# Two layers in one program, on one core: the opening of the first layer, with other places for the turning of the normalised tiles, for fills of constants and for the first group of ternary weights

## Chip, core and metric

One core of a Trainium2 chip runs one program. The metric is the device time of an execution in microseconds (us). Below, TensorE, VectorE, ScalarE and GpSimd are the computing engines (PE, DVE, ACT and POOL in the rows), SyncE (SP) only issues transfers. "L224" is line 224 of the kernel before.

## What is computed

The inputs are x (2 batches of 512 tokens, 256 wide) and the weights of two layers. A layer normalises x and adds an attention branch and a feed-forward branch to it.

```python
xn = _layernorm(x)
x = x + _L0_attn_ref(xn, ...) + _L0_ffn_ref(xn, ...)
xn = _layernorm(x)
x = x + _L1_attn_ref(xn, ...) + _L1_ffn_ref(xn, ...)
```

The first attention is a gated delta rule with 16 key heads and 32 value heads: xn goes through W_qkvz, a causal convolution of four taps and a recurrence. The gates of the recurrence come from a small product:

```python
ba = xn @ W_ba                     # 256 -> 64 columns
beta = sigmoid(b)
g = -exp(A_log) * softplus(a + dt_bias)   # then summed along time
```

The first feed-forward has ternary weights: in groups of 64, each weight becomes -1, 0 or 1 times the mean size of its group, in bf16. The second attention is a softmax attention with experts behind it, the second feed-forward has ternary weights with one threshold for a matrix.

## The kernel before

x lies as eight tiles of 128 tokens. The function `gdn` holds the first layer. For each engine it writes one instruction stream, merged from many small generators: each `yield` gives a due time, and `in_order` sorts all pieces of an engine by their due times. The due times come from the tables `AT`, `FIRST`, `FINAL`, `START` and `GROUPS`; so a number in `START` decides where in its engine's queue a piece stands, and nothing else. An engine works through its queue strictly in this order, and waits on semaphores for the other engines.

The opening (`prep`) does this. VectorE takes the statistics of the eight tiles (L213, L217), GpSimd the reciprocal root (L186), and VectorE normalises the tiles (L224). TensorE turns each tile with two transposes (L268) into one of two banks, and ScalarE copies them to `xT` (L305). Then TensorE turns the convolution weights (L274; VectorE copies them, L229), multiplies `xT` with W_ba (L281, signal `pba`), and begins head 0's projection (L519). The gates follow on VectorE and ScalarE: L234, L235; two exponentials; L238; a logarithm (L314); L241, L242, L243; a sigmoid (L316). TensorE then sums them along time (L286), turns them, VectorE splits them into three bf16 parts (`gp`, signal `pgp`), and SyncE sends these to memory and back as the rows `GL` and `GR`, from which TensorE makes the decay matrices of each head (L532).

Between these pieces stand others:

- GpSimd fills five buffers with constants (`pool_fill`, L1371 to L1375): `GL` and `GR` (needed for the rows), `blk`, `Tf` and `UB` (needed in head 0's triangular inverse), all with the signal `zero`.
- ScalarE casts the ternary weights to bf16, six groups of 1024 columns (L1147).
- VectorE finds each group's scale and two comparisons (`v_ternary`, L1169 to L1176), and GpSimd makes the ternary weights of them in four steps (`pool_ternary`, L1208 to L1214). TensorE turns a finished group (L1233).
- VectorE sums the sizes of the second layer's weights (`v_second`, L1183), which are loaded into the buffers that the casts have read.
- In head 0, GpSimd scales the decay matrices (L1092).

In the gates GpSimd is in its own first ternary group, whose four steps run from 37.76 to 46.37 us.

Of the kernel before, what the change touches and what calls it, by code (L numbers as in the profile page):

```python
# [9 lines left out]
ALU = mybir.AluOpType  # L10
# [3 lines left out]
P = 128  # L14
B, T, D = 2, 512, 256
KD = D // P
# [120 lines left out]

PREP = {"px": -B, "pwba": -1, "psmall": -3, "pcw": -1, "cwp": 1, "cwe": 1, "iota": 2, "const": 15, "pln": 4, "prs": 1, "pxTp": NT, "pxT": NT, "pba": 1, "pgate": 9, "pact": 4, "pgsum": 1, "pgT": 1, "pgp": 5, "pg_d": -6}  # L140


def constants(nc):
# [9 lines left out]
def prep(s, a, c, bank, m, wide, more, small, ints, rows):  # L153
# [34 lines left out]
    def on_vector(v):  # L188
        yield START["const"]
        v.wait_ge(*s["iota"]())  # L190
        ch = Chain(v, s["const"])
        ch.step(v.tensor_scalar(t[0][:, :], part[:, :], C - 1, None, ALU.bitwise_and))
        ch.step(v.tensor_tensor(c["ident"][:, :], part[:, :], col[:, :], ALU.is_equal))
        ch.step(v.tensor_copy(c["identb"][:, :], c["ident"][:, :]))
        ch.step(v.tensor_tensor(c["tri"][:, :], col[:, :], part[:, :], ALU.is_ge))
        ch.step(v.tensor_scalar(c["later"][:, :], c["tri"][:, :], 1.0, 1e30, ALU.subtract, ALU.mult))
        ch.step(v.memset(c["ones"][:, :], 1.0))
        ch.step(v.tensor_scalar(t[3][:, :], t[0][:, :], 4, None, ALU.logical_shift_right))
        ch.step(v.tensor_scalar(t[4][:, :], col[:, :], 4, None, ALU.logical_shift_right))
# [12 lines left out]
        for i in range(NT):  # L212
            ins = v.bn_stats(bn[:, i, :], xa[:, i, :])  # L213
        ins.then_inc(s["pln"].sem, 1)
        v.wait_ge(*s["pln"](0))
        for i in range(NT):
            ins = v.bn_aggr(mv[:, i, :], bn[:, i, :])  # L217
        ins.then_inc(s["pln"].sem, 1)
        v.wait_ge(*s["pln"](1))
        v.tensor_scalar(rs[:, 0:NT], mv[:, :, 1], LN_EPS, None, ALU.add).then_inc(s["pln"].sem, 1)  # L220
        yield START["xn"]
        v.wait_ge(*s["prs"]())
        for i in range(NT):
            ins = v.tensor_scalar(xn[:, i, :], xa[:, i, :], mv[:, i, 0:1], rs[:, i:i + 1], ALU.subtract, ALU.mult)  # L224
        ins.then_inc(s["pln"].sem, 1)

        yield START["cwe"]
        v.wait_ge(*s["cwp"]())
        v.tensor_copy(m["cwall"][:, :, :], bank[3][:, 0:256].rearrange("p (j h) -> p h j", j=4)).then_inc(s["cwe"].sem, 1)  # L229
        yield START["ba"]  # L230
        gate = Chain(v, s["pgate"])
        v.wait_ge(*s["pba"]())
        v.wait_ge(*s["psmall"]())
        gate.step(v.tensor_tensor(four(ta), ba[:, :, VR:2 * VR, :], heads(dtb), ALU.add))  # L234
        gate.step(v.scalar_tensor_tensor(tm[:, :], ta[:, :], -1.0, ta[:, :], ALU.mult, ALU.max))  # L235
        yield START["sp1"]
        v.wait_ge(*s["pact"](0))
        gate.step(v.tensor_scalar(tm[:, :], tm[:, :], 1.0, None, ALU.add))  # L238
        yield START["sp2"]
        v.wait_ge(*s["pact"](1))  # L240
        gate.step(v.scalar_tensor_tensor(sp_[:, :], ta[:, :], 0.0, sp_[:, :], ALU.max, ALU.add))  # L241
        gate.step(v.tensor_tensor(four(g), four(sp_), heads(alog), ALU.mult))  # L242
        gate.step(v.tensor_scalar(g[:, :], g[:, :], -1.0, None, ALU.mult))  # L243
        yield START["gc"]
        v.wait_ge(*s["pgsum"]())
        gate.step(v.tensor_copy(gc[:, :], bank[2][:, 0:W]))
        gate.step(v.tensor_tensor(tm[:, :], bank[2][:, W:2 * W], gc[:, :], ALU.subtract))
        parts = Chain(v, s["pgp"])
        yield START["gp"]
        v.wait_ge(*s["pgT"]())  # L250
        v.tensor_copy(gT[:, :], bank[3][:, 0:W])
        for i in range(3):
            parts.step(v.tensor_copy(gp[:, i, :], bank[3][:, 0:W] if i == 0 else gT[:, :]))
            if i < 2:
                parts.step(v.tensor_tensor(gT[:, :], gT[:, :], gp[:, i, :], ALU.subtract))
        yield START["neg"]
        v.wait_ge(*s["pact"](3))
        gate.step(v.tensor_scalar(tab[:, :, NEG_EG, :, :], tab[:, :, EG, :, :], -1.0, None, ALU.mult))

    def on_tensor(pe):  # L260
        yield START["xTp"]
        pe.wait_ge(*s["pln"](3))
        pe.wait_ge(*s["const"]())
        for n in range(NT):
            if n >= 2:
                pe.wait_ge(*s["pxT"](n - 2))
            for k in range(KD):
                ins = pe.transpose(bank[n % 2][:, k * P:(k + 1) * P], xn[:, n, k * P:(k + 1) * P], c["ident"][:, :])  # L268
            ins.then_inc(s["pxTp"].sem, 1)
        yield START["cwp"]  # L270
        pe.wait_ge(*s["pcw"]())
        pe.wait_ge(*s["const"]())
        for j in range(4):
            ins = pe.transpose(bank[3][:, j * 64:(j + 1) * 64], cwr[:, :, j], c["ident"][0:64, 0:64])  # L274
        ins.then_inc(s["cwp"].sem, 1)
        yield START["pba"]
        pe.wait_ge(*s["pxT"]())
        pe.wait_ge(*s["pwba"]())
        for n in range(NT):
            for k in range(KD):  # L280
                ins = pe.matmul(bank[2][:, n * 64:(n + 1) * 64], xT[:, k, n, :], wba[:, k, :], start=(k == 0), stop=(k == KD - 1))  # L281
        ins.then_inc(s["pba"].sem, 1)
        yield START["pgs"]
        pe.wait_ge(*s["pgate"](5))
        pe.wait_ge(*s["pact"](2))
# [82 lines left out]
    "Sd": 0.43, "osz": 8.28, "ssq": 0.98, "red": 2.0, "rn": 2.56, "ogn": 6.21, "oTp": 5.83, "oT": 9.53, "wout0": 9.74, "wout1": 9.76, "y": 16.57, "RECUR": 92.72, "STEP": 8.48, "OUT": 17.24,  # L368
}
START = {  # L370
    "x": -66.83, "iota": -52.86, "small": -53.83, "const": -55.72, "fill": -10.69, "tb": -73.57, "px": -47.59, "prs": -29.68, "xn": -31.74, "xTp": -33.02, "xT": -18.26, "pba": -9,
    "abeta": 0.1, "ba": -21.44, "asp": -2.4, "sp1": -1.48, "asp2": -0.37, "sp2": 1.52, "pgs": 3.32, "gc": 4, "pgT": 4.82, "gp": 4.99, "atab": 5.32, "neg": 7.42, "g_d": 10.1, "qin": -56.98,
    "qin2": -48.45, "qc": -30.87, "qr": 0.32, "qp": 3.32, "qt": 16.1, "qe": 16.24, "r1": -24.91, "q1s": 7.79, "q1t": 60.96, "q1c": 0.32, "q1p": 2.1, "q1tp": 3.49, "q1e": 2.83, "f0in": 72.01,
    "f0": 66.95, "f0y": 196.81, "fill1": 67.56, "cwp": -28.9, "cwe": -26.59,
# [3 lines left out]
def gdn(nc, a, c, pair, bank, sb, dram, m):  # L378
# [71 lines left out]
    def sp_rows(sp, k):  # L450
        yield at(k)["g"]
        if k:
            sp.wait_ge(*s["Ep"](3, k - 1))
        else:
            sp.wait_ge(*s["zero"](2))
            sp.wait_ge(*s["pg_d"]())
        sp.dma_start(GL[0:3, :, :], m["g_d"][:, k, :].rearrange("r (m t) -> r m t", t=P)).then_inc(s["gl"].sem, 16)
        sp.dma_start(GR[3:6, :, :], m["g_d"][:, k, :].rearrange("r (m t) -> r m t", t=P)).then_inc(s["gl"].sem, 16)
# [23 lines left out]
    def sp_blocks(sp, k):  # L482
# [4 lines left out]
        sp.wait_ge(*s["cm_out"](1, k))  # L487
        if k:
            sp.wait_ge(*s["sub"](17, k - 1))
        for q in range(8):  # L490
            rows = slice(q * 16, (q + 1) * 16)
            cols = slice(q % 4 * 16, (q % 4 + 1) * 16)
# [669 lines left out]
    def v_ternary(v):  # L1162
        ch = Chain(v, s["qthr"])
        for g in range(6):
            yield START["qr"] + GROUPS[g]
            v.wait_ge(*s["qcast"](g))
            if g >= 2:
                v.wait_ge(*pooled(g - 2))
# [1 line left out]
            ch.step(v.tensor_scalar(gsc[:, g % 2, :], gsum[:, g % 2, :], 1.0 / GR64, least, ALU.mult, ALU.max))  # L1170
            ch.step(v.tensor_scalar(gth[:, g % 2, :], gsc[:, g % 2, :], 0.5 + 2.0 ** -9, None, ALU.mult))
            ch.step(v.tensor_scalar(gnt[:, g % 2, :], gth[:, g % 2, :], -1.0, None, ALU.mult))
            yield START["qr"] + GROUPS[g] + 0.8
            v.tensor_tensor(in_groups(tern[g % 2]), in_groups(wb[g]), over_group(gth, g), ALU.is_gt)
            yield START["qr"] + GROUPS[g] + 1.6
            v.tensor_tensor(in_groups(low[g % 2]), in_groups(wb[g]), over_group(gnt, g), ALU.is_lt).then_inc(s["qcmp"].sem, 1)  # L1176

    def v_second(v):
# [23 lines left out]
    def pool_ternary(pool):  # L1202
        ch = Chain(pool, s["qpool"])
        for g in range(6):
            q, ra, w = tern[g % 2], low[g % 2], wb[g]
            yield START["qp"] + GROUPS[g]
            pool.wait_ge(*s["qcmp"](g))
            ch.step(pool.tensor_tensor(q, q, ra, ALU.subtract))  # L1208
            yield START["qp"] + GROUPS[g] + 2.0
            ch.step(pool.tensor_tensor(in_groups(q), in_groups(q), over_group(gsc, g), ALU.mult))  # L1210
            yield START["qp"] + GROUPS[g] + 4.0
            ch.step(pool.tensor_tensor(q, q, w, ALU.subtract))
            yield START["qp"] + GROUPS[g] + 6.0
            ch.step(pool.tensor_tensor(w, w, q, ALU.add))  # L1214

    pooled = lambda g: s["qpool"](4 * g + 3)
# [821 lines left out]
```

## Time and profile before

| | us |
|---|---|
| median of 3 runs | 1763.84 |
| lowest, highest | 1763.68, 1764.48 |
| the execution in the profile | 1767.7 |
| its span, first to last instruction | 1765.9 |

The profile comes from one execution. Its rows are read against its span; the 1.8 us around the span are not in the rows. TensorE is busy for 86% of the span, VectorE for 59%, ScalarE for 48%, GpSimd for 28%.

### The profile page before, as it was taken

How to read it: one execution, taken by the hardware profiler on the slowest of the kernel's cores; microseconds unless marked ns; L12 is line 12 of the kernel's file. 1: busy time of each engine (PE TensorE's matmuls, PEld its weight loads, DVE VectorE, ACT ScalarE, POOL GpSimd, SP SyncE). 2: the span in 40 equal slices, each digit the busy share in tenths (PEclk: the TensorE clock that was granted, in tenths of full speed). 3: DMA queues.
4: the chain of work that ended last, by engine and by line, in shares of the span. 5: the costliest groups of instructions: out<-in, count | busy, mean ns of one | idle time of the engine just before them, and what ended most of it. 6: DMA issues, size and time to landing. Idle time of an engine off the chain costs nothing. (4 is left out here: it accounts for less than half of the span.)

```text
span 1765.9 us, 35602 instructions
## 1 busy us (share of the span) xinstructions
PE 1520.0 (86%) x13996; PEld 1081.2 (61%) x13996; DVE 1048.3 (59%) x2150; ACT 846.0 (48%) x1662; POOL 488.8 (28%) x538
## 2 busy tenths in 40 slices
PE   2547989898998989989899998989799948888999
PEld 1325667676776767667676675767566733454855
DVE  6687675756667575675756767575623132664244
ACT  3334646556555554656555464564433105565210
POOL 3543232332322323232332222323224233110100
PEclk9758999999999999999999999999999979899999
DMA  5113020211101111011110101011200020000200
GB/s 184 42 46 87 8 43 17 46 32 17 28 18 36 38 23 40 8 33 28 22 50 11 40 20 22 26 23 28 79 13 0 1 67 1 2 1 19 54 0 24
DMA packets 142469, 56.39 MB, mean 32 GB/s; under 512 B 109760, under 2 KB 134976, under 8 KB 142048
## 3 DMA queue, kind: packets, MB, share of 16 engines
q1 hardware_dynamic: 132096, 46.10, 11.5%
q10 hardware_dynamic: 10208, 8.01, 1.4%
q8 instruction: 113, 1.85, 0.5%
q14 instruction: 52, 0.43, 0.1%
HBM read 37.11 MB, written 16.97 MB: 31 GB/s over the span
## 5 line engine op out<-in xcount | busy, mean ns | idle before, releaser
L1120 POOL TENSOR_TENSOR og<-og,sz 128x256 f32<-128x256 f32 x128 | 93.2, 728 | 607.5 <-DVE og L1063 378.3
L519 PE MATMUL banks<-wv,xT 128*128 128x512 f32 x256 | 127.3, 634 | 40.4 <-DVE Yv L910 32.8
L910 DVE SCALAR_TENSOR_TENSOR Yv<-banks,cwall,Yv 128x511 f32<-128x511 f32 (+2 forms) x192 | 131.7, 740 | 39.2 <-ACT Yv L751 38.6
L519 PE MATMUL banks<-wqk,xT 128*128 128x512 f32 x256 | 125.1, 615 | 1.0 <-DVE Yk L910 1.0
L1049 DVE TENSOR_TENSOR St<-Sd,banks 128x256 f32<-128x256 f32 x64 | 26.8, 419 | 166.2 <-PE banks L707 165.7
L729 PE MATMUL banks<-wo,oT 128*128 128x256 f32 x512 | 124.4, 385 | 0.8 <-ACT oT L902 0.8
L656 PE MATMUL banks<-wz,xT 128*128 128x256 f32 x512 | 123.2, 384 | 0.0
L897 ACT ACTIVATE junk<-og 128x512 f32<-128x512 f32 x64 | 40.3, 630 | 168.3 <-POOL og L1120 167.9
L702 PE MATMUL banks<-V,A 128*128 128x128 f32 x512 | 93.2, 308 | 19.5 <-ACT V L877 19.5
L656 PEld LDWEIGHTS banks<-wz,xT 128*128 128x128 f32 x512 | 98.3, 195 | 15.6 <-issue 2.1
L519 PEld LDWEIGHTS banks<-wv,xT 128*128 128x128 f32 x256 | 48.4, 202 | 92.7 <-issue 91.5
L729 PEld LDWEIGHTS banks<-wo,oT 128*128 128x128 f32 x512 | 92.6, 190 | 18.2 <-ACT oT L902 5.7
L1127 POOL TENSOR_TENSOR rn<-ss,c_half 128x4 f32<-128x4 f32 x64 | 64.5, 1009 | 126.9 <-DVE ss L1077 126.8
L702 PEld LDWEIGHTS banks<-V,A 128*128 128x128 f32 x512 | 73.9, 205 | 38.0 <-ACT V L877 32.9
L1768 DVE TENSOR_REDUCE mx<-banks 128x1 f32<-128x128 f32 (+3 forms) x128 | 58.3, 488 | 61.1 <-PE banks L1691 58.7
L1092 POOL TENSOR_TENSOR E<-E,nsk 128x1024 f32<-128x1024 f32 x32 | 60.6, 1898 | 119.5 <-DVE nsk L937 113.1
L877 ACT COPY V<-banks 128x256 f32<-128x256 f32 x128 | 47.5, 371 | 81.8 <-PE banks L689 80.5
L869 ACT ACTIVATE QS<-banks,tab 128x128 f32<-128x128 f32 x192 | 59.7, 362 | 39.1 <-DVE R L1042 38.7
L902 ACT ACTIVATE oT<-banks,nw 128x512 f32<-128x512 f32 x64 | 44.1, 690 | 59.0 <-PE banks L721 59.0
L814 ACT ACTIVATE vn<-banks,nrm 128x256 f32<-128x256 f32 x128 | 54.0, 479 | 38.0 <-PE banks L569 37.1
L1042 DVE SCALAR_TENSOR_TENSOR R<-banks,tab,vn 128x128 f32<-128x128 f32 x192 | 57.8, 342 | 23.5 <-PE banks L669 21.4
L519 PEld LDWEIGHTS banks<-wqk,xT 128*128 128x128 f32 x256 | 47.8, 198 | 38.3 <-issue 36.8
(350 smaller groups left out, 3666.6 us busy)
## 6 DMA issues: line engine op xcount, KB each, us to landing
cm_d<-CM SPq DMA_DIRECT2D x32, 256.0 KB, 3.9
wqk<-in_L_attn_W_qkvz SPq DMA_DIRECT2D x8, 512.0 KB, 4.6
wv<-in_L_attn_W_qkvz SPq DMA_DIRECT2D x8, 512.0 KB, 5.0
wz<-in_L_attn_W_qkvz SPq DMA_DIRECT2D x16, 256.0 KB, 2.9
wo<-in_L_attn_W_out SPq DMA_DIRECT2D x16, 256.0 KB, 3.1
blk<-cm_d SPq DMA_DIRECT2D x128, 16.0 KB, 1.8
t_d<-tb SPq DMA_DIRECT2D x16, 128.0 KB, 1.7
Td<-t_d SPq DMA_DIRECT2D x128, 16.0 KB, 1.9
```

The lines of the kernel that those rows point to most:

```text
L519: ins = pe.matmul(bank[b][:, :], xT[:, d, b * S + of_batch, :], w[:, d, :], start=(d == 0), stop=(d == KD - 1))
L656: ins = pe.matmul(bank[7][:, b * 256:(b + 1) * 256], xT[:, d, b * S + q, :], wz[:, d, :], start=(d == 0), stop=(d == KD - 1))
L702: ins = pe.matmul(pK[:, h * DH:(h + 1) * DH], A[k % 2][:, h, n, :], V0[b][:, h, :], start=True, stop=True)
L729: ins = pe.matmul(bank[7][:, b * D:(b + 1) * D], oT[:, b, h, :], wo[k % 2][:, h, :], start=(h == 0), stop=(h == VR - 1))
L814: ins = act.activation(vn[k % 2][:, n, :, :], bank[q % 2][:, b * 256:(b + 1) * 256].rearrange("p (h d) -> p h d", h=VR), ACT.Copy, scale=n ...
L869: ins = act.activation(QS[b][:, h, :], bank[4 + b][:, 256 + h * DH:256 + (h + 1) * DH], ACT.Copy, scale=tab[:, k, EG, h, n:n + 1])
L910: v.scalar_tensor_tensor(y, bank[b][:, 0:T - j], conv_w(k, t)[:, 3 - j:4 - j], y, ALU.mult, ALU.add).then_inc(s["tap"].sem, 1)
L1042: ins = v.scalar_tensor_tensor(R[b][:, h, :], pK[:, h * DH:(h + 1) * DH], tab[:, k, NEG_EG, h, n:n + 1], vn[k % 2][:, n, h, :], ALU.mult, ...
L1092: pool.tensor_tensor(E[:, h, :, :], E[:, h, :, :], nsk[:, h, :].unsqueeze(2).to_broadcast([P, NT, P]), ALU.mult).then_inc(s["nE"].sem, 1)
L1120: pool.tensor_tensor(og[:, n, :, :], og[:, n, :, :], sz[q % 2][:, b, :].rearrange("p (h d) -> p h d", h=VR), ALU.mult).then_inc(s["osz"].s ...
L1127: pool.tensor_tensor(rn[:, q, :, :], ss[:, q, :, :], c["neghalf"][:, 0:B * VR].rearrange("p (b h) -> p b h", b=B), ALU.pow).then_inc(s["rn ...
L1768: v.tensor_reduce(x[:, t, g:g + 1], top[i % 2][:, 0:(t + 1) * P], AX, ALU.max).then_inc(s["mx"].sem, 1)
```

## The change

- GpSimd's fills of `GL` and `GR` wait until all eight tiles are normalised (`fill` at -24.5); the fills of `blk`, `Tf` and `UB` come later in its queue (`fill2` at 14.0). The loads of the rows wait for the first two fills alone, those of `blk` for the third.
- Each normalised tile has its own signal. TensorE turns tile n when it is normalised, and behind tile n it multiplies tile n - 2 with W_ba. The product of all tiles so stands ahead of the convolution weights in TensorE's queue, and no longer behind them.
- VectorE's part of the first ternary group goes directly behind the normalisation (`q0r`). GpSimd's first two steps of it follow the fills of `GL` and `GR` (`q0p`). Its last two keep their due times and wait in addition for `pgp`, the gates' parts. The late fills stand between the third and the fourth step of the second group.

```diff
-PREP = {..., "pln": 4, ...}
+PREP = {..., "pln": 3 + NT, ...}
...
         for i in range(NT):
-            ins = v.tensor_scalar(xn[:, i, :], ..., ALU.subtract, ALU.mult)
-        ins.then_inc(s["pln"].sem, 1)
+            v.tensor_scalar(xn[:, i, :], ..., ALU.subtract, ALU.mult).then_inc(s["pln"].sem, 1)
...
         yield START["xTp"]
-        pe.wait_ge(*s["pln"](3))
         pe.wait_ge(*s["const"]())
-        for n in range(NT):
+        for n in range(NT + 2):
             if n >= 2:
                 pe.wait_ge(*s["pxT"](n - 2))
-            for k in range(KD):
-                ins = pe.transpose(bank[n % 2][:, k * P:(k + 1) * P], xn[:, n, k * P:(k + 1) * P], c["ident"][:, :])
-            ins.then_inc(s["pxTp"].sem, 1)
+            if n < NT:
+                pe.wait_ge(*s["pln"](3 + n))
+                for k in range(KD):
+                    ins = pe.transpose(bank[n % 2][:, k * P:(k + 1) * P], xn[:, n, k * P:(k + 1) * P], c["ident"][:, :])
+                ins.then_inc(s["pxTp"].sem, 1)
+            if n == 2:
+                pe.wait_ge(*s["pwba"]())
+            if n >= 2:
+                for k in range(KD):
+                    ins = pe.matmul(bank[2][:, (n - 2) * 64:(n - 1) * 64], xT[:, k, n - 2, :], wba[:, k, :], start=(k == 0), stop=(k == KD - 1))
+        ins.then_inc(s["pba"].sem, 1)
         yield START["cwp"]
...
-        yield START["pba"]
-        pe.wait_ge(*s["pxT"]())
-        pe.wait_ge(*s["pwba"]())
-        for n in range(NT):
-            for k in range(KD):
-                ins = pe.matmul(bank[2][:, n * 64:(n + 1) * 64], ...)
-        ins.then_inc(s["pba"].sem, 1)
...
-START: "fill": -10.69
+START: "fill": -24.5, "fill2": 14.0, "q0r": -31.0, "q0p": -24.0
...
 sp_rows, head 0
-            sp.wait_ge(*s["zero"](2))
+            sp.wait_ge(*s["zero"](1))
 sp_blocks, ahead of the loads of blk
         if k:
             sp.wait_ge(*s["sub"](17, k - 1))
+        else:
+            sp.wait_ge(*s["zero"](2))
...
 v_ternary
-            yield START["qr"] + GROUPS[g]
+            then = START["qr"] + GROUPS[g] if g else START["q0r"]
+            yield then
...
 pool_ternary
-            yield START["qp"] + GROUPS[g]
+            then = START["qp"] + GROUPS[g]
+            yield then if g else START["q0p"]
             pool.wait_ge(*s["qcmp"](g))
             ch.step(pool.tensor_tensor(q, q, ra, ALU.subtract))
-            yield START["qp"] + GROUPS[g] + 2.0
+            yield then + 2.0 if g else START["q0p"] + 2.0
             ch.step(pool.tensor_tensor(in_groups(q), in_groups(q), over_group(gsc, g), ALU.mult))
-            yield START["qp"] + GROUPS[g] + 4.0
+            yield then + 4.0
+            if g == 0:
+                pool.wait_ge(*s["pgp"](4))
             ch.step(pool.tensor_tensor(q, q, w, ALU.subtract))
...
 pool_fill
         yield START["fill"]
+        pool.wait_ge(*s["pln"]())
         pool.memset(GL[:, :, :], 1.0).then_inc(s["zero"].sem, 1)
         pool.memset(GR[:, :, :], -1.0).then_inc(s["zero"].sem, 1)
+        yield START["fill2"]
         pool.memset(blk[:, :], 0.0).then_inc(s["zero"].sem, 1)
         pool.memset(Tf[:, :, :], 0.0).then_inc(s["zero"].sem, 1)
         pool.memset(UB[0][:, :, :], 0.0).then_inc(s["zero"].sem, 1)
```

## Rows read from the trace of the kernel before

**Rows 1.** Busy time by stretches: us, busy us (instructions) by engine, TensorE's clock, transfers.
```profile
core 0: us, PE busy (x) PEld busy (x) DVE busy (x) ACT busy (x) POOL busy (x), PEclk, DMA share, GB/s
20.00:30.00 10.00, 8.09 (x50) 6.16 (x50) 3.98 (x8) 3.86 (x17) 0.13 (x1) 1.00 0.60 215
...
80.00:90.00 10.00, 3.45 (x25) 2.72 (x24) 9.83 (x11) 2.24 (x4) 9.78 (x6) 1.00 0.40 60
...
220.00:240.00 20.00, 19.28 (x128) 15.15 (x126) 12.61 (x28) 9.84 (x20) 7.68 (x7) 1.00 0.20 55
```

**Rows 2.** Timeline, 13 to 29 us: start, us, engine, line, operation, count [idle before].
```profile
13.36 8.21 DVE L224 TENSOR_SCALAR E<-yacc,mv,rs 128x256 f32<-128x256 f32 x8 [1.77 <-POOL rs L186]
...
18.20 1.93 POOL L1375 MEMSET UB<- 128x2048 f32 x1
18.43 1.99 ACT L1147 CAST UB<-og 128x1024 bf16<-128x1024 f32 x2 [0.57 <-DMA og<-in_L_ffn_w_proj]
...
21.62 4.50 PE L268 MATMUL banks<-c_ident,E 128*128 128x128 f32 x16 [21.62 <-DVE E L224]
22.35 0.86 ACT L305 COPY xT<-banks 128x128 f32<-128x128 f32 x4 [1.93 <-PE banks L268]
...
26.06 0.69 PE L274 MATMUL banks<-c_ident,t 64*128 64x64 f32 x4
...
26.78 0.42 DVE L229 COPY cwall<-banks 128x256 f32<-128x256 f32 x1 [5.22 <-PE banks L274]
28.01 2.35 DVE L1183 TENSOR_REDUCE q_s<-A 128x1 f32<-128x1024 f32 x2 [0.81 <-DMA vn<-in_L_ffn_w]
```

**Rows 3.** Timeline, 26 to 57 us, from the product to head 0's decay.
```profile
26.68 3.79 PE L281 MATMUL banks<-Td,xT 128*128 128x64 f32 x32
...
30.30 3.65 PE L519 MATMUL banks<-wqk,xT 128*128 128x512 f32 x8
...
32.53 0.41 DVE L234 TENSOR_TENSOR CM<-banks,Td 128x256 f32<-128x256 f32 x1
...
33.44 1.22 DVE L1169 TENSOR_REDUCE qsum<-Yk 128x16 f32<-128x1024 bf16 x1
...
35.12 1.28 ACT L314 ACT_TABLE_LOAD   x1
...
37.60 0.29 DVE L238 TENSOR_SCALAR CM<-CM 128x256 f32<-128x256 f32 x1
37.76 2.12 POOL L1208 TENSOR_TENSOR kt<-kt,Yq 128x1024 bf16<-128x1024 bf16 x1 [17.63 <-DVE Yq L1176]
37.92 0.42 ACT L314 ACTIVATE CM<-CM 128x256 f32<-128x256 f32 x1 [1.52 <-DVE CM L238]
...
38.84 1.32 DVE L241 SCALAR_TENSOR_TENSOR CM<-CM 128x256 f32<-128x256 f32 x1 [0.96 <-ACT CM L314]
39.65 0.38 ACT L316 ACTIVATE tab<-banks 128x256 f32<-128x256 f32 x1
...
40.19 2.00 DVE L242 TENSOR_TENSOR CM<-CM,Td 128x256 f32<-128x256 f32 x1
...
42.23 2.09 DVE L243 TENSOR_SCALAR CM<-CM 128x256 f32<-128x256 f32 x1
...
44.37 1.22 PE L286 MATMUL banks<-CM,c_tri 128*128 128x256 f32 x2 [10.42 <-DVE CM L243]
...
56.62 0.61 PE L532 MATMUL banks<-c_later,c_identb 128*128 128x512 bf16 x1 [8.47 <-DMA GR<-g_d]
```

**Rows 4.** Lines by themselves: count, ns shortest/median/longest, first and last start, shape.
```profile
L224 DVE TENSOR_SCALAR E<-yacc,mv,rs x8: 396/444/3592, 13.4 to 21.2; 128x256 f32<-128x256 f32 x8
...
L268 PE MATMUL banks<-c_ident,E x16: 273/421/476, 21.6 to 25.9; 128*128 128x128 f32 x16
...
L549 PE MATMUL banks<-c_ident,Yk x128: 272/273/300, 67.7 to 1216.5; 128*128 128x128 f32 x128
```

**Rows 5.** Timeline, GpSimd at 71 us and VectorE at 131 us, in head 0.
```profile
71.59 3.75 POOL L1092 TENSOR_TENSOR E<-E,nsk 128x1024 f32<-128x1024 f32 x2 [6.47 <-issue]
...
131.54 8.45 DVE L1015 COPY UB<-Ud 32x512 f32<-32x512 f32 x4
```

More of the change, by code:

```diff
@@ L135, in psum @@
     return [pair[i // 2][:, i % 2, :] for i in range(8)], pair
-PREP = {"px": -B, "pwba": -1, "psmall": -3, "pcw": -1, "cwp": 1, "cwe": 1, "iota": 2, "const": 15, "pln": 4, "prs": 1, "pxTp": NT, "pxT": NT, "pba": 1, "pgate": 9, "pact": 4, "pgsum": 1, "pgT": 1, "pgp": 5, "pg_d": -6}
+PREP = {"px": -B, "pwba": -1, "psmall": -3, "pcw": -1, "cwp": 1, "cwe": 1, "iota": 2, "const": 15, "pln": 3 + NT, "prs": 1, "pxTp": NT, "pxT": NT, "pba": 1, "pgate": 9, "pact": 4, "pgsum": 1, "pgT": 1, "pgp": 5, "pg_d": -6}
 def constants(nc):
@@ L223, in on_vector @@
         for i in range(NT):
-            ins = v.tensor_scalar(xn[:, i, :], xa[:, i, :], mv[:, i, 0:1], rs[:, i:i + 1], ALU.subtract, ALU.mult)
-        ins.then_inc(s["pln"].sem, 1)
+            v.tensor_scalar(xn[:, i, :], xa[:, i, :], mv[:, i, 0:1], rs[:, i:i + 1], ALU.subtract, ALU.mult).then_inc(s["pln"].sem, 1)
         yield START["cwe"]
@@ L275, in on_tensor @@
         ins.then_inc(s["cwp"].sem, 1)
-        yield START["pba"]
-        pe.wait_ge(*s["pxT"]())
-        pe.wait_ge(*s["pwba"]())
-        for n in range(NT):
-            for k in range(KD):
-                ins = pe.matmul(bank[2][:, n * 64:(n + 1) * 64], xT[:, k, n, :], wba[:, k, :], start=(k == 0), stop=(k == KD - 1))
-        ins.then_inc(s["pba"].sem, 1)
         yield START["pgs"]
@@ L370 @@
 START = {
-    "x": -66.83, "iota": -52.86, "small": -53.83, "const": -55.72, "fill": -10.69, "tb": -73.57, "px": -47.59, "prs": -29.68, "xn": -31.74, "xTp": -33.02, "xT": -18.26, "pba": -9,
+    "x": -66.83, "iota": -52.86, "small": -53.83, "const": -55.72, "fill": -24.5, "fill2": 14.0, "q0r": -31.0, "q0p": -24.0, "tb": -73.57, "px": -47.59, "prs": -29.68, "xn": -31.74, "xTp": -33.02, "xT": -18.26, "pba": -9,
     "abeta": 0.1, "ba": -21.44, "asp": -2.4, "sp1": -1.48, "asp2": -0.37, "sp2": 1.52, "pgs": 3.32, "gc": 4, "pgT": 4.82, "gp": 4.99, "atab": 5.32, "neg": 7.42, "g_d": 10.1, "qin": -56.98,
@@ L1172, in v_ternary @@
             ch.step(v.tensor_scalar(gnt[:, g % 2, :], gth[:, g % 2, :], -1.0, None, ALU.mult))
-            yield START["qr"] + GROUPS[g] + 0.8
+            yield then + 0.8
             v.tensor_tensor(in_groups(tern[g % 2]), in_groups(wb[g]), over_group(gth, g), ALU.is_gt)
-            yield START["qr"] + GROUPS[g] + 1.6
+            yield then + 1.6
             v.tensor_tensor(in_groups(low[g % 2]), in_groups(wb[g]), over_group(gnt, g), ALU.is_lt).then_inc(s["qcmp"].sem, 1)
@@ L1205, in pool_ternary @@
             q, ra, w = tern[g % 2], low[g % 2], wb[g]
-            yield START["qp"] + GROUPS[g]
+            then = START["qp"] + GROUPS[g]
+            yield then if g else START["q0p"]
             pool.wait_ge(*s["qcmp"](g))
             ch.step(pool.tensor_tensor(q, q, ra, ALU.subtract))
-            yield START["qp"] + GROUPS[g] + 2.0
+            yield then + 2.0 if g else START["q0p"] + 2.0
             ch.step(pool.tensor_tensor(in_groups(q), in_groups(q), over_group(gsc, g), ALU.mult))
-            yield START["qp"] + GROUPS[g] + 4.0
+            yield then + 4.0
+            if g == 0:
+                pool.wait_ge(*s["pgp"](4))
             ch.step(pool.tensor_tensor(q, q, w, ALU.subtract))
-            yield START["qp"] + GROUPS[g] + 6.0
+            yield then + 6.0
             ch.step(pool.tensor_tensor(w, w, q, ALU.add))
```

## The prediction

> **What bounds the kernel now.** I read the busy time by stretches first. Late on TensorE is the bound: from 220 to 240 us it is busy for 19.28 of 20. In the opening it is not: from 80 to 90 us TensorE is busy for 3.45 of 10 and VectorE for 9.83 [rows 1]. So the opening is a chain of single steps, and a step that ends earlier there moves all that follows, if it lies on the chain. The timeline of the first 57 us gives the chain. The reader is to see five things in it.
>
> First, the eight normalisations (L224) take 8.21 us together, while one of them needs 396 ns at best and the slowest 3592 [rows 2, 4]. GpSimd runs five fills beside them; the last, of 2048 columns, takes 1.93 us and ends at 20.13 [rows 2]. An instruction of VectorE is held until the fill is over.
>
> Second, ScalarE is busy with casts until 20.42 and copies no turned tile before 22.35 [rows 2]. Third, VectorE waits at 28.01 for the second layer's weights, on which its four L1183 reductions work, and only behind them, at 32.53, come the gates (L234) [rows 2, 3]. Fourth, between the gates' first two steps and the third (L238, 37.60) stands the first ternary group, from 33.44 on: 4.2 us [rows 3]. Fifth, GpSimd's half of that group starts at 37.76 (four steps of about 2.1 us), and beside it L241, L242 and L243 need 1.32, 2.00 and 2.09 us; L238, of L243's kind and size with GpSimd idle, needs 0.29 [rows 3]. L286 on TensorE then starts at 44.37, and L532, with which head 0 begins, at 56.62, behind the trip of the gates through memory [rows 3].
>
> **The change part by part.** *Fills behind the normalisation.* GpSimd has nothing to do beside L224 any more. At 396 ns the first, and somewhat closer than that behind it, the eight end at 16.0 instead of 21.57, between 2.3 and 3.2 us after 13.36 (eight times 0.29, as L238, or 0.40). This is 5.6 us off VectorE, but hardly off the chain: ScalarE's casts hold the copies until 20.42 in any case [rows 2]. The copies of tile 0 (four copies in 0.86, two to a tile) then end at 20.9, where TensorE may turn tile 2; that is 1.9 us ahead of now.
>
> *The first ternary group ahead of the gates.* Its VectorE part goes in at 16.0. The two fills left (2048 columns each, so 1.9 each by L1375) run beside it and can hold one of its small steps for up to 3.6 us, as the worst L224. It ends between 20.2 and 23.8, before VectorE has anything else to do, as the next in its queue is the copy of the convolution weights (L229), which waits for TensorE [rows 2, 4]. So it costs nothing while TensorE takes longer than 23.8, and GpSimd's first two steps, 4.2 us behind it, are over by 28.
>
> *Turning and gate product by turns.* L274, which L229 waits for, now comes behind all of the product (L281). VectorE's order is L229, L1183, gates, so whoever is late here makes the gates late. A tile costs TensorE two transposes and four records of L281. At full clock a record of L281 takes 3.79/32 = 0.118 us, and a transpose I put at 0.13: 0.73 a tile. What the clock is has to be weighed. The column reads 1.00 from 20 to 30 us [rows 1], but the transposes L268 take 421 ns in the median and 273 at best, where the same shape in L549 takes 273 in the median [rows 4]: most of L268's 4.50 us were at the lower level, 1.2 GHz, and the level rose as they went on. At the lower level I put a tile at 1.25, between 1.1 (by 421/273) and 1.45 (everything double). From 20.9 I take the lower level for as long as it lasted there, some 4.3 us: 3.45 tiles by 25.25, the other 2.55 in 1.9, the last two products in 0.95, then L274 in 0.69: 28.75. L229 adds 0.42: 29.2, so the reductions start 1.2 later than their weights allow (28.01).
>
> The Trainium skill ("TensorE: Matmul & The Clock Gate", Part 1) says that the throttled clock is the default and that activity releases it. The transposes' durations agree with it against the column. By the column (2.4 GHz from the start) L274 would end at 27 and the weights would bind, and the saving below would be 6.9 us; by the rule it is 5.7.
>
> *The gates without company.* From 29.2: reductions 4.52 (28.01 to 32.53) gives 33.7; L234 and L235 0.91 gives 34.6; ScalarE's two exponentials, estimated from L316's 0.38 at 0.6 together, 35.2; the table load 1.28, 36.5; Ln (L314) 0.42, 36.9. Then VectorE needs L241 to L243, unheld 0.42, 0.42 and 0.29 by L234 and L238 with gaps: 38.1, or 38.6 if L241 again begins 0.5 behind Ln's end. ScalarE needs another load of 1.28 and L316's 0.38: 38.6. TensorE waits for both, so L286 starts at 38.65 instead of 44.37: **5.7 us** earlier [rows 3]. From there to L532 nothing is changed: 12.25 us, now as before.
>
> *GpSimd's last two steps behind the gates, and the late fills.* The two steps, 2.1 each, now start when the gates' parts are written; they run while these travel through memory, and TensorE asks for the group only between two pieces of head 0's decay. They can hold one small step of VectorE's second group by up to 2.1 us, and nobody waits for that group at once. The late fills (3344 columns, 3.1 us by L1375's 1.93 for 2048) stand ahead of the last step of that group and so ahead of L1092. GpSimd idles 6.47 us before L1092 with no one to wait for [rows 5]. 3.1 and 2.1 are 5.2: it stays hidden with 1.3 to spare. If none of the two steps were covered, 4.2 more, L1092 would come 2.9 late. Were the cover wholly gone, 3 us of the gain is the price.
>
> *Waits at nothing.* The split of the fills' count for the row loads and the block loads asks for fills that are done long before; the eight increments of L224 take no time on the engine. No DMA is added or moved.
>
> **The sum.** 5.7 us off the opening, if what follows moves as a block. Bounds: 1.3 (rival 1) to 6.9. The execution in the profile took 1767.7, 3.9 above the median of the runs, 1763.84; so 1762.0 for it and 1758.1 for the runs.
>
> **The rivals.** *1, TensorE stays at 1.2 GHz.* It turns two tiles at 14, idles for six microseconds, and then does small work; if that work doesn't release the clock, six tiles take 7.5 and two products 1.7 from 20.9, L274 one more: 31.1. The reductions start at 31.6. Then head 0's projection (L519, 3.65 now) takes up to twice as long, to 38.4, and ScalarE's taps on it stand ahead of the exponentials, which end between 37.6 and 39.6 instead of at 35.2. The gain is 1.3 to 3.3, some 1761.5. For it: L268's medians. Against it: L281 and L519 behind L268 are fast now. The same page of the skill lets the clock fall in idle stretches.
>
> *2, the opening moves and the rest doesn't follow.* Something between 57 and 160 us that I take as moved is tied elsewhere, above all GpSimd with its 1.3 us to spare, or the held VectorE steps there. The gain is then 0 to 3, 1762.5. For it: GpSimd gets 7.3 us more to do behind the gates. Against: L1092's 6.47 idle, and that no DMA or wait in that stretch is bound to the clock time.
>
> *3, slower: more holds in head 0.* VectorE is full there and loses much to GpSimd's groups three to six: the four copies L1015 take 8.45 us [rows 5], when by L238's pace they need two. If L1092 and the groups come later against VectorE's steps, each step caught costs about 2 us. The gain is used up from three such steps on, and the time is over 0.2% longer from five on: 1768. Against it: each of these groups starts when a VectorE step ends, so the order against the steps behind it is fixed by VectorE's own queue and moves along.
>
> **How the numbers follow.** A measurement of this kernel can tell about 0.2%, 3.5 us, from no change. Forecast 0.68, from 1755.5 (the full clock's 6.9, and 1.4 more if fewer steps of VectorE are held later) to 1760.2; rival 1 0.13 and rival 2 0.12, all within the bound; rival 3 0.07. Faster 0.68, same 0.25, slower 0.07. For 8 in 10 the range reaches over rival 1 and into rival 2: 1755.5 to 1762.6; the likeliest case alone has 1755.5 to 1760.2.
>
> **What would show it.** In the changed profile: L224's eight in under 3.2 us; the fills behind 16; the first ternary reduction at 16 and the group over by 24; L274 (now behind the product) ending at 27 to 29.5; L1183 at 28 to 29.5; the gates' three last steps at 0.4, 0.4 and 0.3; L286's successor at 38.7, L532's at 50.9. L1092's successor with idle time ahead of it. If L274 ends at 31 or later, rival 1 holds; if the decay product comes at 51 and the span is less than 3 us shorter, rival 2. The forecast is wrong if TensorE's by-turns work is slower than 1.45 a tile, or if the reductions are held by something other than L229 and their weights.

## The result, and the profile after

| | median, us | runs | ratio to the kernel before, 95% interval |
|---|---|---|---|
| kernel before, first comparison | 1767.37 | 20 | |
| changed kernel | 1761.75 | 20 | 0.9968 [0.9955, 0.9981] |
| kernel before, last comparison | 1771.0 | 17 | |
| changed kernel again | 1763.89 | 12 | 0.9951 [0.9928, 0.9973] |

The change makes the kernel faster, by 3.4 to 8.0 us in the first comparison (1 - 0.9981 and 1 - 0.9955 of 1767.37) and by 4.8 to 12.8 in the last. Single executions of one kernel lie some 20 us apart (1761.43 to 1782.56 for the kernel before), so a profiled execution says nothing about totals. It does show the order of the steps. The changed kernel's own took 1770.99, more than the median of the kernel before. The kernel before had medians of 1767.37 to 1771.0 in the four comparisons made, so each ratio below is against the kernel before in the same comparison.

The first view of the profile after is the timeline of 13 to 31 us, against [rows 2]. The first number is the start in us, the second the duration of the group.

```profile
13.05 2.67 DVE L224 TENSOR_SCALAR E<-yacc,mv,rs 128x256 f32<-128x256 f32 x8 [1.77 <-POOL rs L186]
...
15.78 1.79 POOL L1377 MEMSET GL<- 6x2048 bf16 x1 [2.77 <-DVE E L224]
...
17.65 1.74 DVE L1173 TENSOR_SCALAR qthr<-qscale 128x16 f32<-128x16 bf16 x1
...
19.42 0.17 DVE L1174 TENSOR_SCALAR qnthr<-qthr 128x16 f32<-128x16 f32 x1
...
20.06 0.69 PE L268 MATMUL banks<-c_ident,E 128*128 128x128 f32 x2 [5.36 <-ACT xT L304]
...
20.54 0.95 PE L274 MATMUL banks<-Td,xT 128*128 128x64 f32 x4
...
29.00 0.74 PE L280 MATMUL banks<-c_ident,t 64*128 64x64 f32 x4
...
30.12 2.33 DVE L1185 TENSOR_REDUCE q_s<-A 128x1 f32<-128x1024 f32 x2
```

L224 takes 2.67 us instead of 8.21. The fills begin behind it, and one step of the group runs into them: L1173 takes 1.74 where L1174, of the same size and behind the fills, takes 0.17. TensorE goes on at 20.06, when ScalarE, done with its casts at 19.67, has copied tile 0, and it needs 1.17 us from one tile to the next (21.29, 22.46, 23.63 and so on). The conv-weight transposes (now L280) end at 29.74, and the reductions (L1185) start at 30.12.

The second view is one line by itself, against [rows 4]: count, ns shortest/median/longest.

```profile
L268 PE MATMUL banks<-c_ident,E x16: 421/421/475, 13.6 to 26.2; 128*128 128x128 f32 x16
```

Before, the shortest of these sixteen transposes took 273 ns; now it takes 421, as the median does. TensorE turned all tiles at its lower level, 1.2 GHz. (The column of the granted clock reads 1.00 here too, as in [rows 1]; in the opening it is the durations that tell the level.)

The third view is the timeline from the projection to head 0's decay, against [rows 3].

```profile
29.67 5.32 PE L520 MATMUL banks<-wqk,xT 128*128 128x512 f32 x8
...
33.37 0.69 ACT L752 ACTIVATE Yk<-banks,cwall 128x512 f32<-128x512 f32 x1 [6.29 <-PE banks L520]
...
34.62 0.41 DVE L233 TENSOR_TENSOR CM<-banks,Td 128x256 f32<-128x256 f32 x1
...
35.03 0.69 ACT L752 ACTIVATE Yk<-banks,cwall 128x512 f32<-128x512 f32 x1 [0.96 <-PE banks L520]
...
35.73 0.41 ACT L310 ACTIVATE CM<-CM 128x256 f32<-128x256 f32 x1
...
38.38 0.43 DVE L240 SCALAR_TENSOR_TENSOR CM<-CM 128x256 f32<-128x256 f32 x1 [1.84 <-ACT CM L313]
...
39.30 0.29 DVE L242 TENSOR_SCALAR CM<-CM 128x256 f32<-128x256 f32 x1
...
39.70 1.11 PE L285 MATMUL banks<-CM,c_tri 128*128 128x256 f32 x2 [4.72 <-DVE CM L242]
...
51.76 0.61 PE L533 MATMUL banks<-c_later,c_identb 128*128 128x512 bf16 x1 [8.35 <-DMA GR<-g_d]
```

The projection (L520) takes 5.32 us instead of 3.65. The gates' second step ends at 35.50, and the exponential of them (L310) starts at 35.73, right behind ScalarE's second tap on the projection (L752, 35.03). L240, L241 and L242 need 0.43, 0.42 and 0.29 instead of 1.32, 2.00 and 2.09. The sums start at 39.70 instead of 44.37, the decay product at 51.76 instead of 56.62: 4.86 us earlier.

The fourth view is GpSimd with the late fills, against L1092 of [rows 5].

```profile
59.98 0.33 POOL L1380 MEMSET blk<- 128x272 f32 x1
...
66.24 3.75 POOL L1093 TENSOR_TENSOR E<-E,nsk 128x1024 f32<-128x1024 f32 x2 [1.20 <-issue]
```

L1093 (L1092 before) still has idle time ahead of it: 1.20 us instead of 6.47.

### The profile page after: what moved, and what is told of

Read it like the earlier page. It is cut to its first block and busy times, and to the rows that moved or that the text cites. A ratio compares the mean times of both kernels' runs of the same rounds, so it can differ in the third digit from the quotient of the medians.

```text
span 1769.2 us, 35609 instructions
## 1 busy us (share of the span) xinstructions
PE 1522.2 (86%) x13996; PEld 1083.4 (61%) x13996; DVE 1043.0 (59%) x2150; ACT 846.1 (48%) x1662; POOL 487.9 (28%) x538
## 5 line engine op out<-in xcount | busy, mean ns | idle before, releaser
L520 PE MATMUL banks<-wv,xT 128*128 128x512 f32 x256 | 132.7, 657 | 50.3 <-DVE Yv L911 42.7
L520 PE MATMUL banks<-wqk,xT 128*128 128x512 f32 x256 | 125.7, 618 | 0.4 <-DVE Yk L911 0.3
L520 PEld LDWEIGHTS banks<-wv,xT 128*128 128x128 f32 x256 | 50.3, 210 | 105.8 <-issue 104.5
L1093 POOL TENSOR_TENSOR E<-E,nsk 128x1024 f32<-128x1024 f32 x32 | 60.6, 1899 | 114.0 <-DVE nsk L938 112.8
L520 PEld LDWEIGHTS banks<-wqk,xT 128*128 128x128 f32 x256 | 48.1, 199 | 38.7 <-issue 37.2
```

The costliest lines, as they stand in the source:

```text
L520: ins = pe.matmul(bank[b][:, :], xT[:, d, b * S + of_batch, :], w[:, d, :], start=(d == 0), stop=(d == KD - 1))
L1093: pool.tensor_tensor(E[:, h, :, :], E[:, h, :, :], nsk[:, h, :].unsqueeze(2).to_broadcast([P, NT, P]), ALU.mult).then_inc(s["nE"].sem, 1)
```

## The experiments

My theory in the prediction: the first ternary group held the gates, and TensorE keeps its lower level for some 4 us. The rivals: it keeps it throughout, and ScalarE's taps on the projection then make the exponentials late; or the rest doesn't follow; or VectorE is held more often in head 0. The decay product's start (L532 before, L533 after) is the mark that all experiments share; 51.76 and, in its second profile, 52.54 are the changed kernel's.

**The five fills back beside the normalisation.** The wait for `pln` and the second due time are taken out of `pool_fill`:

```diff
-        pool.wait_ge(*s["pln"]())
         pool.memset(GL[:, :, :], 1.0)...
-        yield START["fill2"]
         pool.memset(blk[:, :], 0.0)...
```

Expected: 

> The changed kernel with all five fills beside the normalisation again, as before. My theory (the group's place is what pays, the fills' place pays nothing, because ScalarE's casts hold the copies of turned tiles until 19.6 and VectorE waits for the convolution weights until 29.8 in any case): the eight normalisations take 8.2 us again instead of 2.7, the first ternary reduction starts at 21.3 instead of 15.6, and head 0's first decay product still starts between 51.4 and 52.1 (changed kernel 51.76, before 56.62); the time is that of the changed kernel. Rival (the fills' place pays): the 5.5 us come back, decay product at 55 or later, and the time is that of the kernel before.

```profile
52.14 0.61 PE L533 MATMUL banks<-c_later,c_identb 128*128 128x512 bf16 x1 [8.31 <-DMA GR<-g_d]
```

Measured: L224 8.21 us again, the group from 21.43, the decay product at 52.14; ratio 0.9978 [0.9953, 1.0002]. The fills' place alone is worth nothing that shows: ScalarE's casts end at about 20 in any case.

**The group back behind the gates.** `START["qr"]` and `START["qp"]` instead of `q0r` and `q0p` for group 0, without the wait for `pgp`.

Expected: 

> The changed kernel with the first ternary group in its old place in both queues, VectorE's part between the gates' second and third step and GpSimd's four steps behind it without the wait for the gates' parts. My theory: 4.2 us of the group stand in the gates again, and GpSimd's steps hold the last three gate steps for about 4.3; less the 1.5 for which ScalarE and not VectorE is last now. The decay product starts between 57.5 and 59, later than in the kernel before (56.62), as the turning by turns alone has made the gates start later (34.62 against 32.53); the time is 1 to 2 us above the kernel before. Rival (the turning by turns saves by itself): decay product at 55 or earlier.

```profile
39.80 0.29 DVE L237 TENSOR_SCALAR CM<-CM 128x256 f32<-128x256 f32 x1
...
46.58 1.22 PE L285 MATMUL banks<-CM,c_tri 128*128 128x256 f32 x2 [10.43 <-DVE CM L242]
...
58.74 0.61 PE L533 MATMUL banks<-c_later,c_identb 128*128 128x512 bf16 x1 [8.39 <-DMA GR<-g_d]
```

The sums start at 46.58 and the decay product at 58.74, 7 us behind the changed kernel; the ratio is 1.001 [0.9989, 1.003]. With the group between the gates, nothing is left of the gain.

**TensorE in its old order**, each tile still turned as it is normalised: all tiles, the conv weights, then the whole product.

Expected: 

> The changed kernel with TensorE's old order: all eight tiles turned, then the convolution weights, then the product of all tiles. My theory (by turns costs): VectorE's copy of the convolution weights at 25 instead of 29.8, the reductions at 27.4 (bound by their weights), the gates at 32 instead of 34.6; the projection ends at 32 to 34 instead of 35, so the exponentials end at 33.5 to 35 instead of 36.1, and the decay product starts between 49 and 50.7; the time 1 to 2.5 us below the changed kernel. Rival (by turns saves): the decay product at 52.5 or later.

```profile
24.36 7.09 PE L280 MATMUL banks<-Td,xT 128*128 128x64 f32 x32
...
31.24 5.73 PE L520 MATMUL banks<-wqk,xT 128*128 128x512 f32 x8
...
37.01 0.69 ACT L752 ACTIVATE Yk<-banks,cwall 128x512 f32<-128x512 f32 x1 [1.25 <-PE banks L520]
...
53.75 0.61 PE L533 MATMUL banks<-c_later,c_identb 128*128 128x512 bf16 x1 [8.33 <-DMA GR<-g_d]
```

The product takes 7.09 instead of the 3.79 that I reckoned with, and the decay product comes at 53.75, not 49 to 50.7: the expectation was wrong, since it took the upper level for granted. The ratio, 0.9962 [0.9939, 0.9984], can't be told from the changed kernel's. The gates' second step ends at 32.83, yet the exponentials end at 38.11, behind the tap at 37.01. So ScalarE's queue was late, not VectorE's. By turns, TensorE is done with the projection 1.2 to 2.0 us earlier (34.99 and 35.82 in the changed kernel's two profiles, 36.97 here) while it is at the lower level.

**TensorE kept busy** ahead of the tiles and behind tile 1, with products of 512 columns into a bank that nothing reads:

```diff
         pe.wait_ge(*s["const"]())
+        for _ in range(8):
+            pe.matmul(bank[7][:, :], c["ones"][:, :], tri4, start=True, stop=True)
...
+            if n == 1:
+                (six more of these)
```

Expected: 

> The changed kernel with eight further matrix products of 512 columns on TensorE ahead of the turning and six behind tile 1, into a bank that nobody reads then; no result changes. My theory (TensorE is at 1.2 GHz while it turns tiles by turns, 1.17 us a tile, because it stood idle before): a tile takes 0.7 to 0.85 us, the convolution weights' transposes end at 26.5 to 27.5 instead of 29.7, the projection takes 3.7 instead of 5.3, and the decay product starts between 48.5 and 49.7. Rival (a tile takes 1.17 by the hand-over between the engines, not by the clock): a tile stays at 1.1 or more, and the decay product at 51.5 or later.

```profile
21.41 0.56 PE L279 MATMUL banks<-Td,xT 128*128 128x64 f32 x4
...
26.50 3.70 PE L525 MATMUL banks<-wqk,xT 128*128 128x512 f32 x8
...
49.97 0.61 PE L538 MATMUL banks<-c_later,c_identb 128*128 128x512 bf16 x1 [8.38 <-DMA GR<-g_d]
```

The tiles take 0.62 each and the projection 3.70: TensorE is at its upper level, and the opening is 1.8 us shorter than the changed kernel's (the decay product, at 49.97, comes 0.3 later than expected). The total is not: 1.0022 [1.0002, 1.0041]. In its one profile, nine of the thirteen steps from one head's exchange (the copy of `CM` through memory) to the next, from head 1 to head 14, took 76.0 to 79.1 us, but such steps are in the other kernels too: six and three of thirteen in the changed kernel's two profiles, two to four in the three of the kernel before. From head 1 to head 14 this profile took 994.5 us, those five 980.9 to 989.4. Whether the added products cause the longer steps, and why the total is longer, is not settled; no run separated the eight from the six.

**The group's move alone**: fills and TensorE as in the kernel before.

Expected: 

> Only the group's move of the change: all five fills beside the normalised tiles again, TensorE held until all eight tiles are normalised, its old order. The group's scales then run beside the fills, on VectorE until about 21.5 us, and TensorE starts turning at about 21.5 in one go, as in the kernel before. Theory A, that the short early burst of turning (13.6 to 14.7 us in the changed kernel, then 5.4 us without work) is what keeps TensorE at its lower level: here there is no early burst, so the products of the gates take 3.8 us and the projection 3.7 as before, the taps of ScalarE end near 35, and the first decay product starts at 50 to 51. Theory B, that the clock in the opening is low for another reason (the kernel changed elsewhere): products 7.1, projection 5.5, decay product at 54 to 55. Total against the kernel before: A 5 to 6 us faster, B 1 to 3 faster.

```profile
27.34 7.09 PE L280 MATMUL banks<-Td,xT 128*128 128x64 f32 x32
...
34.22 6.21 PE L520 MATMUL banks<-wqk,xT 128*128 128x512 f32 x8
...
57.14 0.61 PE L533 MATMUL banks<-c_later,c_identb 128*128 128x512 bf16 x1 [8.27 <-DMA GR<-g_d]
```

Theory A falls: without an early burst, in the very order of the kernel before, the product takes 7.09. The decay product, at 57.14, comes later than theory B had it too (54 to 55): the projection took 6.21, and the exponentials end behind its taps, at 41.57. The ratio is 0.9985 [0.9967, 1.0002].

**No early burst**: in the changed kernel, TensorE waits for the sixth cast before the first tile (`pe.wait_ge(*s["qcast"](5))`).

Expected: 

> The changed kernel, with TensorE held until ScalarE's six casts are done, so that the turning of the first two tiles at 13.6 us falls away and all eight are turned in one go from 19.7. Theory A, the early burst keeps the lower level: the tiles by turns go from 1.17 us to about 0.73 some 4 us after the start, the conv transposes end near 28, the projection takes 3.7 and ends near 31.7, exponentials end 34.5, decay product 50 to 50.5. Theory B: 1.17 us a tile to the end, one tile more behind the casts, decay product 52.5 to 53. Against the changed kernel A 1.3 to 1.8 us less up to the decay product, B 0.8 to 1.2 more.

```profile
31.18 6.31 PE L521 MATMUL banks<-wqk,xT 128*128 128x512 f32 x8
...
54.24 0.61 PE L534 MATMUL banks<-c_later,c_identb 128*128 128x512 bf16 x1 [8.32 <-DMA GR<-g_d]
```

Theory A falls again: 1.17 us a tile to the end, the projection 6.31, the decay product 1.7 to 2.5 us later, 1.2 more than theory B had. The time, 0.9965 [0.9946, 0.9984], shows nothing of it.

**The kernel before, twice more.** If neither the burst nor the order decides the level, the first profile of the kernel before may have been a chance.

Expected of the first: 

> The kernel before, unchanged, for a second profiled execution. In the first, TensorE turned all tiles from 21.62 us and rose to its upper level some 4 us later (gate products 3.79, projection 3.65). In seven kernels with the change or a part of it the rise came 13 to 18 us after the turning set in, with and without an early burst. Theory A, the rise 4 us after the start belongs to the kernel before: products 3.8 and projection 3.7 again, first decay product at 56.6. Theory B, it was a chance of that one execution: products 7.1, projection 5.5 to 6.4; since the reductions and the first group fill VectorE and the exponentials wait for ScalarE's taps behind the projection, the decay product then comes 1 to 4 us later, at 57.5 to 61.

Expected of the second: 

> A third profiled execution of the kernel before, so that one odd execution can't settle it alone. A: products 3.8, decay 56.6. B: products 7.1, decay 57.5 to 61.

The first of them, from the product on:

```profile
26.55 7.09 PE L281 MATMUL banks<-Td,xT 128*128 128x64 f32 x32
...
33.43 5.23 PE L519 MATMUL banks<-wqk,xT 128*128 128x512 f32 x8
...
39.40 0.40 ACT L311 ACTIVATE CM<-CM 128x256 f32<-128x256 f32 x1
...
39.84 1.35 DVE L238 TENSOR_SCALAR CM<-CM 128x256 f32<-128x256 f32 x1 [1.00 <-ACT CM L311]
...
43.33 2.22 DVE L242 TENSOR_TENSOR CM<-CM,Td 128x256 f32<-128x256 f32 x1
...
45.58 2.09 DVE L243 TENSOR_SCALAR CM<-CM 128x256 f32<-128x256 f32 x1
...
47.72 1.22 PE L286 MATMUL banks<-CM,c_tri 128*128 128x256 f32 x2 [9.06 <-DVE CM L243]
...
59.85 0.61 PE L532 MATMUL banks<-c_later,c_identb 128*128 128x512 bf16 x1 [8.35 <-DMA GR<-g_d]
```

And the second:

```profile
27.35 7.09 PE L281 MATMUL banks<-Td,xT 128*128 128x64 f32 x32
...
60.70 0.61 PE L532 MATMUL banks<-c_later,c_identb 128*128 128x512 bf16 x1 [8.40 <-DMA GR<-g_d]
```

Theory B holds both times: 7.09 for the product of [rows 3] that took 3.79 there, and the decay product at 59.85 and 60.70 instead of 56.62. The execution from which I predicted was the odd one; why TensorE rose early in it no run shows. Against the other two the changed kernel's opening is 8.1 us shorter (60.28 - 52.15, the means of two profiles each).

The four cases of the two main parts then stand like this, all with TensorE at the lower level through the gates' product:

| decay product starts, us | group behind the gates | group ahead of them |
|---|---|---|
| TensorE and fills as before | 59.85, 60.70 | 57.14 |
| TensorE by turns, fills behind | 58.74 | 51.76, 52.54 |

The group alone brings 3.1 us, the rest alone 1.5, both 8.1; each part alone has one profile, and repeats lie 0.8 apart. Each hides the other: the third gate instruction (L238) waits for the exponentials, late by TensorE and the taps, and stands in VectorE's queue behind the group. With the rest alone the exponentials end at 37.29, and the group still holds that instruction to 39.80, 2.5 us. With the group alone the exponentials, at 41.57, hold it; about 1 us of that may be chance, as the projection took 6.21 there, 5.23 and 5.30 in the kernel before, and 5.32 and 6.16 in two executions of the changed kernel.

**The changed kernel again.**

Expected: 

> The changed kernel, unchanged, for a second profiled execution and more times. Opening as in the first: 1.17 us a tile, decay product at 51 to 52.5. In the later heads the first execution lost 5.7 us in heads 5 to 7 to extra stretches at the lower level; if these are a chance of the execution, here most heads take 75 to 75.5 and the last exchange starts near 1222 to 1227 instead of 1230. The time against the kernel before: ratio 0.995 to 0.998.

```profile
52.54 0.61 PE L533 MATMUL banks<-c_later,c_identb 128*128 128x512 bf16 x1 [8.30 <-DMA GR<-g_d]
```

The opening repeats: the exponentials end at 36.97, the sums start at 40.53, the decay product at 52.54 (the projection took 6.16 this time). The last head's exchange started at 1222.29, not at 1230.06 as in the first profile. Of that, 5.0 us lie in heads 5 to 7, which took 231.9 us in the first profile and 226.9 here (226.1 to 227.9 in the three of the kernel before): that loss was the execution's own. In each of these heads of the first profile the granted clock fell to 0.50 in two or three stretches; most other heads have one.

**The second layer's sums later**: `r1` from -24.91 to 7.5, and the product that uses them (`q1s`) from 7.79 to 12.0.

Expected: 

> The changed kernel with the four sums over the second layer's weights (4.66 us of VectorE ahead of the gates) moved behind the second ternary group, and the one product of TensorE that needs them behind the q projection. If the gates are what is late, the exponentials come 4 us earlier and the decay product at 47 to 48. If ScalarE's two taps on the projection are what is late, as the trace of the changed kernel reads, the gates stand ready at 30.6 us instead of 35.5, nothing else moves, and the decay product stays at 51.5 to 52.

```profile
30.43 0.42 DVE L234 SCALAR_TENSOR_TENSOR CM<-CM 128x256 f32<-128x256 f32 x1
...
35.13 0.69 ACT L752 ACTIVATE Yk<-banks,cwall 128x512 f32<-128x512 f32 x1 [1.03 <-PE banks L520]
...
51.60 0.61 PE L533 MATMUL banks<-c_later,c_identb 128*128 128x512 bf16 x1 [8.29 <-DMA GR<-g_d]
```

The gates are ready at 30.85, and nothing else moves: the tap at 35.13 holds the exponentials, and the decay product starts at 51.60. So in the changed kernel the reductions and the gates' own start are not what binds. The ratio, 0.9993 [0.9971, 1.0015], has an interval that overlaps both of the changed kernel's.

**The gates first.** As the last, and the conv-weight transposes ahead of the tiles, ScalarE's two taps of head 0 behind the sigmoid, VectorE's three behind the gates' parts:

```diff
-"k0": -5.09, "k1": 2, "k2": 3, "k3": 5,
+"k0": 0.15, "k1": 5.0, "k2": 5.01, "k3": 5.02,
```

Expected: 

> As the last, and also: the four conv-weight transposes ahead of the tiles on TensorE, ScalarE's two key taps of head 0 behind the sigmoid, VectorE's three behind the three parts of the sums. Then nothing of the key convolution stands ahead of the gates: gates at 29 to 29.5 us, exponentials end 30.7, third gate instruction 33.8, the sums wait for the projection and start at 35, decay product at 46.3 to 47. If the rest follows, the total is 4 to 5.5 us below the changed kernel's; if something else (the key taps, the sums behind the second group) is late next, 0 to 3.

```profile
30.95 0.40 ACT L309 ACTIVATE CM<-CM 128x256 f32<-128x256 f32 x1
...
34.67 0.68 ACT L751 ACTIVATE Yk<-banks,cwall 128x512 f32<-128x512 f32 x1
...
35.51 0.59 PE L284 MATMUL banks<-CM,c_tri 128*128 128x256 f32 x2
...
46.31 0.61 PE L532 MATMUL banks<-c_later,c_identb 128*128 128x512 bf16 x1 [8.34 <-DMA GR<-g_d]
```

As expected: the exponential now starts at 30.95, ahead of the taps (34.67), and the decay product at 46.31. The ratio is 0.9934 [0.9911, 0.9957], clear of the late sums' 0.9993 in the same comparison; it overlaps the changed kernel's two. What the late sums alone did not bring comes once the taps stand behind; the conv-weight transposes, 0.74 us of TensorE, were moved in the same run, and no run separates them from the taps.

**The copies early as well**: ScalarE's eight copies of turned tiles go from behind the sixth cast to behind the first (`xT` from -18.26 to -29.9).

Expected: 

> As e8_gates_first, and ScalarE's eight copies of turned tiles moved from behind the sixth cast to behind the first. In e8 TensorE stood from 15.1 to 20.9 us because ScalarE was casting. Now the tiles by turns run from 14.5 at 1.17 us each, the gate products end near 24.5, gates at 24.5 to 25 us, exponentials end 26.3, third gate instruction 29.4, the sums again wait for the projection (24.5 to 30.5), decay product at 41 to 41.5; total 4 to 5 us below e8 if the rest follows. Against: the second layer's weights are then sent for 9 us later and the casts of the second to sixth group come behind; if a later group or these weights are late next, the total gains 0 to 3.

```profile
24.68 2.15 DVE L234 SCALAR_TENSOR_TENSOR CM<-CM 128x256 f32<-128x256 f32 x1
...
28.07 0.40 ACT L309 ACTIVATE CM<-CM 128x256 f32<-128x256 f32 x1
...
32.04 0.67 PE L284 MATMUL banks<-CM,c_tri 128*128 128x256 f32 x2 [3.38 <-ACT tab L314]
...
43.27 0.61 PE L532 MATMUL banks<-c_later,c_identb 128*128 128x512 bf16 x1 [8.29 <-DMA GR<-g_d]
```

TensorE no longer stands between 15 and 21 us, and the gates begin at 24.22. Then the casts that were passed hold the exponentials to 28.07, and the sums start at 32.04 rather than 30.5: 43.27 instead of 41 to 41.5. The median is 1751.92, the ratio 0.9888 [0.9859, 0.9916], which just overlaps the last one's. In the same comparison the changed kernel had 0.9951 [0.9928, 0.9973]: this version beats it and the kernel before.

## Why the prediction was right and wrong

The sign was right, and the time, 1758.1 against 1761.75, lies within the wide range. It lies outside the range of the likeliest case, which ended at 1760.2, because the base, the median of three runs, was 1763.84, and that of twenty 1767.37, from which the same sum gives 1761.7; so the time fell on rival 1's figure, 1761.5, though the gain did not. The gain was 5.7 against 5.6 and 7.1 (the two differences of medians), and that this fits is luck in part: the opening moved by 8.1 at one level of TensorE, and the interval of the total cannot tell 5.7 from nearly 8. The step that failed is the clock: "From 20.9 I take the lower level for as long as it lasted there, some 4.3 us."

- *The fills and the group*: right. L224 under 3.2 (2.67); the group starts at 15.64 and is over at 21.99, between the bounds 20.2 and 23.8; two of its steps were held by the fills (0.72 and 1.74 where 0.17 is the free duration), 2.1 us together. The copies of tile 0 come at about 20, as the casts let them.
- *TensorE by turns*: wrong in the clock. A tile at the lower level was forecast at 1.25 and took 1.17, but it stayed at 1.17 throughout, where 0.73 was forecast from the fourth on. L280 should have ended at 28.75 and ended at 29.74, with a start 0.8 us earlier than reckoned; that is between the forecast's latest, 29.5, and rival 1's sign, 31. Rival 1's premise held; its end of 31.1 was too late by the same early start and the smaller tile.
- *The exponentials*: forecast to end at 35.2, they ended at 36.14 and 36.97, since the slow projection put the taps ahead of them. That is rival 1's mechanism. The forecast had the gates bind here, and the late sums show that they did not.
- *The gates without company*: right in each size. L240 to L242 0.43, 0.42 and 0.29; from the exponentials' end to the sums 3.56 (3.45 forecast); from the sums to the decay product 12.06 (12.25 forecast).
- *The late fills*: right. L1093 has 1.20 us of idle time left; 1.3 was forecast.
- *The sum*: the opening's term, 5.7, was too small. Measured against the first profile it is 4.86, but that profile's own TensorE had risen early. Against the kernel before at the same level it is 8.1: the exponentials' end comes 3.7 us earlier (39.80 and 40.67 before, 36.14 and 36.97 after), and the stretch from there to the sums is 4.3 shorter (7.92 and 7.85 before, 3.56 twice after). I took the level of one execution for a property of the kernel, on both sides of the difference. Of the kernel before the weakness of that was in the rows: L268 ran from 273 to 476 ns.
- *Rival 1's conclusion*, a gain of 1.3 to 3.3, fails although its premise holds, because the kernel before runs at the lower level as well. Rival 2: its sign, a decay product at 51 and a span not 3 us shorter, is there by the letter, as the profiled span was 1769.2 us against 1765.9; but single executions lie 20 us apart. The stretch that it named, 57 to 160 us, does follow: head 1's exchange starts at 163.21 and 163.18 in the changed kernel and at 170.19 and 172.75 in the two later profiles of the kernel before (167.54 in the first), 8.3 earlier in the means of two (the rows of one each stand below). Of the total, 8.1 lies just above the first interval (3.4 to 8.0) and inside the second (4.8 to 12.8); how much of it reaches the end can't be told better than that. Rival 3, slower, did not occur.

Head 1's exchange in the second profile of the kernel before, and in the first of the changed kernel:

```profile
170.19 1.23 SPq L486 DMA_DIRECT2D cm_d<-CM  x2
```

```profile
163.21 1.23 SPq L485 DMA_DIRECT2D cm_d<-CM  x2
```

The rule of the Trainium skill ("TensorE: Matmul & The Clock Gate", Part 1) that the throttled clock is the default fits the sixteen transposes at 421 ns and more. That activity releases it fits the run with products ahead of the tiles, at 0.62 a tile. In the changed kernel TensorE turned and multiplied from 20.06 to 29.74 and was at the lower level to the end of it; in the first profile of the kernel before it was up for the product that began at 26.68.

## What to carry to other kernels

Before a chain is costed from one profile, see whether the steps in it ran at a level that the next execution will share; a line whose shortest and longest differ by a factor is the sign. Where two late things end in one wait, cost both together and each alone: here 1.5 and 3.1 made 8.1, perhaps 1 us of it by chance. And read every queue on the chain, not only the engine that computes it: ScalarE's two taps, then its casts, were each late next, and moving them, with the second layer's sums and the conv-weight transposes, brought the kernel to 0.9888.

## What the runs showed of the hardware

- Three executions of the same kernel turned the same tiles in the same order, and the same 32 products took 3.79, 7.09 and 7.09 us; the decay product moved by 3.2 to 4.1 us with it.
- A fill of only 6 partitions held a 16-column step of VectorE (L1173) for 1.74 instead of 0.17 us (0.17 again in the first experiment, where the group came behind the fills), as the wide fills held L224. GpSimd's group steps do the same: L234 took 2.15 instead of 0.43 in the last experiment, beside such a step at 24.65.
- Added products that made TensorE faster where it is late (1.17 to 0.62 a tile) came with a total 0.2% above the kernel before (1.0002 to 1.0041). The reason is open.
